# Another order of the side jobs in a fused attention and feed-forward layer

**Profiler page.** How to read it: one execution, slowest core, us unless ns; L and a number is a source line. 1 busy time by engine, 2 the same in 40 slices (tenths; PEclk the granted TensorE clock), 3 DMA queues, 4 the chain that set the end, 5 groups by cost and what they waited for, 6 DMA issues and landing times.

```text
span 872.5 us, 15489 instructions
## 1 busy us (share of the span) xinstructions
PE 791.9 (91%) x4955; PEld 237.3 (27%) x4957; DVE 714.3 (82%) x924; ACT 616.9 (71%) x1181; POOL 146.0 (17%) x163
## 2 busy tenths in 40 slices
PE   7489999899999999999988999989998999889976
PEld 4012222222322223322322223332232223222323
DVE  7689998898898888898978988889888988988212
ACT  3027878778777877778766887768876787778861
POOL 3000200420020401511020500702020200201021
PEclk9579999999999999999999999999999999999998
DMA  3750000082230000064212000026222000000000
GB/s 114 177 120 2 2 2 14 1 185 43 39 88 3 2 2 2 27 126 102 39 55 39 2 2 3 26 58 134 39 51 52 1 2 3 26 2 2 2 25 12
DMA packets 26130, 35.45 MB, mean 41 GB/s; under 512 B 5376, under 2 KB 14336, under 8 KB 26048
## 3 DMA queue, kind: packets, MB, share of 16 engines
q1 hardware_dynamic: 26048, 34.42, 17.6%
HBM read 18.94 MB, written 15.47 MB: 39 GB/s over the span
## 4 chain that ended last, share of the span: by engine, by line
PE 65%; DVE 18%; ACT 6%; issue 5%; DMA 4%; SPq 1%; POOL 0%; POOLq 0%; ACTq 0%; DVEq 0%
PE pv_bank L449 24%; PE score_bank L418 22%; DVE neg_max L767 12%; PE row_bank L435 7%; ACT probs L638 6%; PE row_bank L545 4%; PE score_bank L538 3%; DMA stacked_max<-max_row 2%; DMA q_op<-stacked_max 1%; PE score_bank L468 1%; PE row_bank L496 1%; DVE max_parts L730 1%; PE score_bank L480 1%; DVE max_parts L728 1%; DVE stats L675 1%
## 5 line engine op out<-in xcount | busy, mean ns | idle before, releaser
L767 DVE TENSOR_REDUCE neg_max<-row_bank 128x1 f32<-128x1024 f32 x512 | 613.2, 1221 | 98.6 <-PE row_bank L435 93.5
L638 ACT ACTIVATE probs<-score_bank 128x512 f32<-128x512 f32 x1024 | 550.7, 599 | 169.6 <-PE score_bank L418 167.1
L435 PE MATMUL row_bank<-k_op,q_op 51*128 51x512 bf16 x1024 | 328.6, 392 | 40.1 <-DVE neg_max L767 27.1
L418 PE MATMUL score_bank<-q_op,k_op 54*128 54x512 bf16 x1024 | 327.9, 383 | 26.2 <-ACT probs L638 14.6
L449 PE MATMUL pv_bank<-probs,v_cur 128*32 128x512 f32 x2048 | 273.6, 606 | 0.7 <-ACT probs L638 0.7
L418 PEld LDWEIGHTS score_bank<-q_op,k_op 54*128 54x128 bf16 x1024 | 74.3, 93 | 343.0 <-ACT probs L638 307.0
L435 PEld LDWEIGHTS row_bank<-k_op,q_op 51*128 51x128 bf16 x1024 | 70.3, 94 | 103.4 <-DVE neg_max L767 87.5
L804 POOL TENSOR_SCALAR rstd<-mean_var 128x4 f32<-128x4 f32 x16 | 3.7, 232 | 432.6 <-DVE mean_var L683 328.9
L449 PEld LDWEIGHTS pv_bank<-probs,v_cur 128*32 128x32 f32 x2048 | 40.3, 108 | 81.8 <-issue 59.7
L545 PE MATMUL row_bank<-wt,hid 128*128 128x128 f32 x256 | 36.2, 286 | 1.2 <-ACT hid L628 0.8
L538 PE MATMUL score_bank<-x1T,wt 128*128 128x512 f32 x64 | 35.2, 639 | 0.0
(11 more groups left out here) (96 smaller groups left out, 391.3 us busy)
## 6 DMA issues: line engine op xcount, KB each, us to landing
q_op<-stacked_q SPq DMA_DIRECT2D x32, 192.0 KB
k_op<-stacked_k SPq DMA_DIRECT2D x32, 192.0 KB
stacked_q<-q_parts SPq DMA_DIRECT2D x16, 192.0 KB, 2.8
stacked_k<-k_parts SPq DMA_DIRECT2D x16, 192.0 KB, 3.0
xT<-x_t SPq DMA_DIRECT2D x4, 512.0 KB, 4.5
stacked_q<-q_parts SPq DMA_DIRECT2D x16, 128.0 KB, 3.0
stacked_k<-k_parts SPq DMA_DIRECT2D x16, 128.0 KB, 3.1
resid_in<-x SPq DMA_DIRECT2D x8, 256.0 KB, 2.7
```

The costliest lines, as they stand in the source:

```text
L418: nc.tensor.matmul(bank[:], k_op[rows, 2 * g + pair, c * P:(c + 1) * P], q_op[rows, 2 * g + pair, qh * HALF:(qh + 1) * HALF], start=True, ...
L435: mm = nc.tensor.matmul(half_of(bank, kh), q_op[r:r + KB, 2 * g + pair, q0:q0 + P], half_of(k_op[r:r + KB, 2 * g + pair], kh), start=True, ...
L638: nc.scalar.activation(probs[:, c % PROBS_RING, hh, :], bank[:], ACT.Exp).then_inc(S["score_read"], 1)
L767: nc.vector.tensor_reduce(neg_max[:, unit % 2, hh, t:t + 1], bank[:], AX_X, ALU.max, negate=True).then_inc(S["row_read"], 1)
```

**Timings so far.**

| what | value |
|---|---|
| time, median of 3 runs | 875.53 us (875.23 to 879.5) |
| the profiled execution: time, span | 874.57 us, 872.5 us |
| TensorE busy | 791.9 us (91%) |
| VectorE busy | 714.3 us (82%) |
| ScalarE busy | 616.9 us (71%) |
| GpSimd busy | 146.0 us (17%) |
| row maxima on VectorE, 512 | 613.2 us busy, 98.6 us idle before them |
| TensorE waiting for a row bank (VectorE), for a score bank (ScalarE) | 27.1 us, 14.6 us |

**Task.**

```python
q, k, v = split(x @ Wq.T + bq), split(x @ Wk.T + bk), split(x @ Wv.T + bv)
q_stp, k3, v3 = q @ Wqs.T + bqs, k @ Wks.T + bks, v @ Wvs.T + bvs
cross_kv = cross(k3, v3)
scores = (q @ k^T + q_stp @ cross_kv^T) * temp            # per head, 1024 x 1024
x = layernorm(x + (softmax(scores) @ v) @ Wo.T + bo)
x = layernorm(x + relu(x @ W1 + b1) @ W2 + b2)            # 128 -> 512 -> 128
```

**Modification.** Only the tables of places change. In the tail the four ffn1 and the four ffn2 stand at steps 0, 4, 8 and 12 of their units instead of every second step in a row; norms, oT, wo, stats1, x1T and stats2 move by some steps. The projections go to steps 2, 6 and 14 (q and ac also elsewhere), from unit 0 to unit 5 instead of unit 1 to unit 4. The jobs themselves are the same.

```diff
 def tail_jobs(half):
-    jobs = {(0, 0): [("resid", half)], (0, 14): [("oT", half)], (1, 0): [("wo", half)], (1, 1): [("stats1", half)],
-            (1, 12): [("x1T", half)], (3, 7): [("stats2", half)]}
-    for t, at in enumerate(((0, 4), (0, 6), (0, 8), (0, 12))):
+    jobs = {(0, 0): [("resid", half)], (1, 0): [("oT", half)], (1, 4): [("wo", half)], (1, 5): [("stats1", half)],
+            (1, 14): [("x1T", half)], (3, 13): [("stats2", half)]}
+    for t, at in enumerate(((0, 4), (0, 8), (0, 12), (0, 14))):
         jobs[at] = [("norm", (half, t))]
-    for c, at in enumerate(((1, 14), (2, 0), (2, 2), (2, 4))):
-        jobs[at] = [("ffn1", (half, c))]
-    for t, at in enumerate(((3, 0), (3, 2), (3, 4), (3, 6))):
-        jobs[at] = [("ffn2", (half, t))]
+    for n, at in enumerate((0, 4, 8, 12)):
+        jobs[2, at] = [("ffn1", (half, n))]
+        jobs[3, at] = [("ffn2", (half, n))]
     return jobs

 PROJECT = {(0, 0): [("x_load", 0)],
-           (1, 2): [("q", 0)], (1, 4): [("q", 1)], (1, 5): [("split", 0)], (1, 6): [("ac", 0)], (1, 8): [("ac", 1)],
-           (2, 6): [("bd", 0)], (2, 8): [("bd", 1)], (2, 12): [("k", 0)], (2, 14): [("k", 1)],
-           (3, 8): [("k", 2)], (3, 12): [("k", 3)], (3, 13): [("split", 1)], (3, 14): [("kbias", 0)], (3, 15): [("split", 2)],
-           (4, 0): [("v", 0)], (4, 2): [("v", 1)],
+           (0, 6): [("q", 0)], (1, 2): [("q", 1)], (1, 3): [("split", 0)], (1, 8): [("ac", 0)], (1, 12): [("ac", 1)],
+           (2, 2): [("bd", 0)], (2, 6): [("bd", 1)], (2, 14): [("k", 0)],
+           (3, 2): [("k", 1)], (3, 6): [("k", 2)], (3, 14): [("k", 3)], (3, 15): [("split", 1)],
+           (4, 2): [("kbias", 0)], (4, 3): [("split", 2)], (4, 6): [("v", 0)], (5, 2): [("v", 1)],
            (4, 14): [("store", 0), ("store_kb", 0)], (4, 15): [("store", 1)], (5, 4): [("store", 2)], (5, 6): [("store", 3)]}
```

**After the run.** Slower: a run takes 0.59% more time than it did.

The kernel became slower: 882.18 us, median of 6 runs (881.17 to 888.12), against 876.27 us before (6 runs, 875.23 to 879.5). The ratio is 1.0059, 95% interval 1.0031 to 1.0087. The profiled execution has a span of 879.1 us against 872.5 us.

What follows compares the result with a forecast made beforehand. TensorE and VectorE were taken to bound the stretch in turns, with two row banks keeping them close. Gains of 4.5 + 2 + 2 less 3, about 5.5 to 6 us, gave 869.5 us, from 860 to 878.

Steps and rivals of the forecast that it cites:

- a plain pair next to a heavy one takes TensorE's 2.06 us: Tail's ffn1 pairs alternating with plain pairs: 5.18 us for two pairs, bound by TensorE, instead of 5.48.
- 0.3 us a job, 8.5 us in all: Gain from spaced jobs: 4.5 us in five halves without projections, 2 in the first batch, 2 in the middle batches.
- The gain from alternating: Heavy and plain pairs in turn: three in four ffn1 gain 0.3 us, 0.9 us for a half.
- a spaced job in a row bank loses up to 0.5 us: Jobs that take a row bank, such as ffn2: spacing loses up to 0.5 us each, about 0.2 expected for fifteen ffn2.
- The 3 us that I set against the gain for the ffn2: Expected loss from spacing fifteen ffn2, about 0.2 us each, 3 us back.
- the ffn1 of the middle batches would gain nothing from spacing: Middle batches: units with both tail and projections stay full; 2 us counted only for projections that fall between norms.

**Why the prediction was wrong.**

I forecast 869.5 us, faster, and 882.18 us were measured, 0.6% slower.

**Main cause.** The new places put other work beside the split of the row maxima, four small VectorE instructions at step 7 of each unit that cut the maxima into bf16 parts. Take the time from one product of probabilities and values to the next as the length of a pair of steps: in both kernels it is made up of the same few prices, 2.39 to 2.46 us for a plain pair, 3.13 with an ffn1, 3.48 with a job that takes a row bank. The 30 pairs with the split took 9.7 us more beyond these prices than before (13.8 instead of 4.1), and all other pairs up to the end of the row maxima 4.2 us less. An ffn2 at step 8 makes the pair 3.93 to 4.21 us where 3.48 is usual; stats1 at step 5 sends VectorE's statistics and GpSimd's normalisation into it (2.90 to 3.32 instead of 2.39 to 2.45); and a GpSimd instruction stretches a 0.17 us cast of the split to 1.04 us. With only two row banks TensorE stands still then, up to 1.89 us. Moving one ffn2 of each half from step 8 to step 10 took 3.8 us off the pairs concerned in the trace, though the time of that run (881.23 us, 1.0018 of before, 0.9989 to 1.0046) can't tell it from the change. Moving all that the change had put there away from the split, on VectorE and on GpSimd, with the ffn1 as widely spaced as in the change, brought 869.55 us, ratio to before 0.9913 (0.9888 to 0.9938), and 2.9 us in these pairs.

**The step that failed: a plain pair next to a heavy one takes TensorE's 2.06 us.** I read the plain pair as bound by VectorE's two maxima of 1.18 us each (2.36 us), which a heavy neighbour would leave time for, and counted 0.3 us a job, 8.5 us in all. The plain pair took 2.39 to 2.46 us beside any neighbour. TensorE makes four score tiles after each product with the values and has three banks for them; the fourth waits for ScalarE's first exp. With half of the maximum left out it stayed at 2.46 us; with half of the exp left out it fell to 2.24. That VectorE's two maxima come to nearly the same length hid it. The trace of before could have told: behind the last row maximum, where VectorE has none to take, its plain pairs still take 2.39 us, with 0.47 us of waiting for ScalarE. The gain from alternating was none: with the ffn1 alone spaced, the ratio was 1.0016 (0.9984 to 1.0047).

**The second step: a spaced job in a row bank loses up to 0.5 us.** I took that from a norm and a plain pair that alternated at 6.36 us, but that plain pair held the transposition of the maxima (step 10), which makes any pair 2.88 to 2.94. Jobs in a row bank cost 3.48 us a pair in a row or alone. The 3 us that I set against the gain for the ffn2 came near the 3.7 us that they did cost by luck: one in four stood beside the split.

**What was not in the sum.** I priced jobs by their neighbours and left out the fixed work of a unit, the split at step 7 with GpSimd's work that follows some steps behind a job. I also left out real gains. GpSimd's split of q moved partly off step 7: the pair with the transposition, right behind it, fell from 4.43 to 3.04 us in the first batch and from 3.93 to 2.88 in the second and third. And stats2 moved behind step 10: before, the transfer of the next unit's maxima stood on SyncE behind the store that waits for stats2, and TensorE waited for it at six changes of units, 6.2 us in all; after, never there, and five of these pairs got 3.3 us shorter beyond their prices. Against that, in the last batch two ffn1 moved behind the end of the row maxima, where a pair went from 1.53 to 2.90 and another from 2.39 to 3.51 us, and the q at step 6 of unit 0 waited 1.3 us for its input in the second batch.

**What was right.** The work did not change, and an ffn1 pair takes 3.13 us (once 3.22) wherever it stands among the row maxima. That the ffn1 of the middle batches would gain nothing from spacing came true, but none of the others gained either.

**What to carry to other kernels.**

Before spacing jobs evenly, list the fixed work of each period, on every engine, also what a job sets off on another engine some steps later, and keep jobs for the same engine away from it: here a distance of one pair of steps was worth 0.6 us for each ffn2. Look at the queue of transfers in the same way: a store that waits holds back what stands behind it. When two engines have nearly the same pace, a back-to-back run of one does not show that it is the bound; look at what the other waits for, whether a ring of few banks gives the same period, and whether some stretch leaves one of the two without work. A price read from one pair of steps should be checked against everything else that stands in that pair.

**What the runs showed of the hardware that was not expected.**

VectorE's small instructions can last as long as a GpSimd instruction beside them: casts of 0.17 us took 1.04 us beside GpSimd's split of the key bias and, in the kernel before, 0.80 to 2.04 us beside its split of q, and with stats1 two steps earlier an instruction with two inputs took 1.14 us; each ended within 0.04 us of GpSimd's instruction. Beside GpSimd's normalisation of 0.8 us a tile they took 0.17 to 0.32 us, and row maxima beside the split of q kept their 1.22 us.

A wait of TensorE can cost more than itself. After the 1.89 us in unit 4 of the second batch the granted clock was 0.66 over the next 5 us, some two thirds of them at the lower of its two levels, 1.2 instead of 2.4 GHz; in the run with the ffn2 moved it was 0.53 for 7 us after a wait of 1.90 us, nearly all of them. It need not: the same wait of 1.89 us in unit 4 of the third batch of the kernel after, behind the same work, left the clock at 1.00, and the next pair of steps took 2.88 us instead of 3.97. What decides between the two is not shown. A wait of 1.3 us for the input of q was followed by matmuls at their usual 0.39 us. Windows of the kernel after, second and third batch:

```profile
370.00:375.00 5.00, 4.86 (x24) 1.06 (x28) 3.12 (x6) 2.45 (x6) 0.00 (x0) 0.66 0.01 2
577.00:582.00 5.00, 4.68 (x36) 1.33 (x33) 4.02 (x5) 3.34 (x8) 0.00 (x0) 1.00 0.03 7
```
